# Expert weights fetched per sorted tile, and gate and value produced transposed

## The chip, the cores and the metric

One NeuronCore of a Trainium2 chip runs the whole program. The metric is the device time of one execution in microseconds (us). The core's engines are TensorE (PE, with its weight loads shown apart as PEld), VectorE (DVE), ScalarE (ACT), GpSimd (POOL) and SyncE (SP), which here only issues transfers. Each runs its own list of instructions in order and waits on semaphores.

## The reference, cut to what matters

Sixteen sequences of 512 tokens with 128 channels pass two layers. Layer 0 adds to `x` a causal attention with 16 heads of 64, and a block with its own attention (16 heads of 8) and a mixture of experts. Layer 1 adds a blockwise attention and a feed-forward part with rounded 4-bit values. The change touches only the mixture of experts of layer 0:

```
logits = h @ router_w                                  # 4 experts
expert_idx = argmax(logits)
for e in range(4):
    gate_raw, value = split(h @ expert_wv[e], 2)       # 128 -> 512 and 512
    y = gate_raw * sigmoid(gate_raw) * value @ expert_proj[e]   # 512 -> 128
    out += where(expert_idx == e, y, 0)
```

All is in float32, and every token goes through one expert only.

## The kernel before, in words

**The pipeline.** Sequences are independent, and the kernel works on up to four of them at once. One call of `run(i, nxt, nn, prv)` does the large attention and the experts of sequence `i`, the small attention of `nxt`, the first norms and projections of `nn`, and layer 1 of `prv`. There are 16 such iterations with an `i`, and some at both ends without one. In each, every engine walks through an order written out by hand (`ORDERS`), a list of steps; the function of a step waits for what it needs and issues its instructions. Since each engine's list is fixed, a late step holds up all that stands behind it in the list.

**The sort.** The router's choice is turned into a place for each token (`place`, on DVE): tokens are grouped by expert, each expert's group begins on a new tile of 128 rows, and there are at most `SORTED` = 7 such tiles. `expert_i` holds for each tile the number of its expert. POOL scatters the normed rows to `h_sorted` in memory, SP loads them back sorted (`load_sorted`, L640 to L642), and later POOL gathers the results from `y_sorted`.

**The experts.** The weights of all four experts lie in on-chip memory for the whole run: `wgv` (128 x 4 x 1024) and `wdn` (128 x 4 x 512), loaded before the loop. The step `sort` of TensorE transposes the seven tiles into `hsT` (L1615) and then loads the seven expert numbers into registers (L1618). For tile j there follow:
- `gate` j: one product, `hsT` tile times the 512 gate columns of the expert, chosen by the register (L1626), into bank 2 or 3.
- `value` j: the same with the 512 value columns (L1635), into bank 0 or 1.
- ACT takes the tanh of the gate (L895). DVE forms the gated half (L1187) and the product `ym` (L1198). Tokens lie on the partitions.
- `turn` j: TensorE transposes the four 128 x 128 pieces of `ym` (L1642), and ACT copies them out as `ymT` (L902).
- `down` j: four products that add up, `ymT` times the expert's `wdn` (L1648). ACT copies the result to `ysort` (L907).

When all seven are done ACT stores `ysort` (L913).

**What stands around it.** In the same stretch TensorE works on the exponentials of `nxt` (`exps`, L1723 and L1725; `attend`, L1744), the feed-forward part of `prv` (`gate1` L1868, `up1` L1873, `transpose_hq` L1882) and the projections of `nn` (`project`, L1683). Right before it come the transposition of the row maxima (`shift_rows`, L1711) with a small copy by SP (L659), and the output projection `ao` (L1659, 32 products). SP's list is, in each iteration: keep a copy of `xn`, load `xres`, load the sorted rows, load the next `xin` (L647), copy the maxima (L659), copy the split operands into `qst` and `kst` (`split`, L670, 18 copies), store the output (L681).

## Time and profile before

| what | us |
|---|---|
| median of three runs | 3374.2 |
| lowest and highest of them | 3372.18 and 3394.67 |
| profiled execution, its own time | 3380.11 |
| its span, first to last instruction | 3378.3 |

| engine | busy us | share of the span | instructions |
|---|---|---|---|
| PE | 2893.4 | 86% | 17423 |
| PEld | 1612.7 | 48% | 17423 |
| DVE | 2296.7 | 68% | 7719 |
| ACT | 1738.4 | 51% | 4252 |
| POOL | 870.8 | 26% | 1140 |

In a timeline a row gives the start in us, the length in us, the engine, the line and operation, the tiles written and read, the count of merged instructions, and in brackets the engine's idle time before it with what ended it; "issue" means that the profile shows nothing that it waited for. Lengths of matmuls overlap, so the pace is read from one start to the next.

### The profile page before, as it was taken

Reading aid. Unit: us, or ns where it says so; the run is one execution under the profiler, and the core shown is the slowest. Engines: PE = TensorE matmul, PEld = TensorE weight load, DVE = VectorE, ACT = ScalarE, POOL = GpSimd, SP = SyncE. Lnnn points to the kernel's source line nnn. Section 1 sums busy time; section 2 is a strip of 40 time slices with the busy share of each in tenths; the row PEclk is TensorE's granted clock in tenths of the full one; section 3 lists DMA queues with packets and bytes.
Section 4 is the critical chain, followed back from the end, with each engine's and each line's share of the span. In section 5 each row is a group of like instructions: output and inputs, shape, how many; then the busy total and the mean of one; then the engine's idle time right before and its main releaser. Section 6 shows DMA issues by size and latency. Waiting matters only on the chain.

```text
span 3378.3 us, 51928 instructions
## 1 busy us (share of the span) xinstructions
PE 2893.4 (86%) x17423; PEld 1612.7 (48%) x17423; DVE 2296.7 (68%) x7719; ACT 1738.4 (51%) x4252; POOL 870.8 (26%) x1140
## 2 busy tenths in 40 slices
PE   1589899898989899898989989898988989899854
PEld 1145455454645455463545545454554545454432
DVE  5565777767677777768777676776767677755442
ACT  1255555565555556555555555554555555455521
POOL 0010222323231232323122232312223232222323
PEclk7699899899989989999999999898999999899965
DMA  4130303020020303012030301103030110300000
GB/s 108 23 47 8 49 2 59 2 40 20 15 45 2 58 2 47 13 21 39 2 58 2 47 13 26 34 5 55 2 47 13 26 33 7 50 2 21 1 12 3
DMA packets 112907, 89.32 MB, mean 26 GB/s; under 512 B 11202, under 2 KB 107268, under 8 KB 112644
## 3 DMA queue, kind: packets, MB, share of 16 engines
q1 hardware_dynamic: 93956, 70.25, 13.1%
q0 software_dynamic: 4096, 8.40, 1.1%
q10 hardware_dynamic: 14592, 7.34, 0.8%
q8 instruction: 143, 2.34, 0.3%
q14 instruction: 120, 0.98, 0.1%
HBM read 27.05 MB, written 16.19 MB: 13 GB/s over the span
## 4 chain that ended last, share of the span: by engine, by line
PE 56%; DVE 13%; issue 8%; POOL 8%; DMA 7%; ACT 4%; SPq 4%; POOLq 0%; DVEq 0%; ACTq 0%
PE ps L1589 6%; PE ps L1824 5%; PE ps L1604 5%; PE ps L1659 4%; DMA yg<-y_sorted,place_i 4%; PE ps L1566 4%; DVE ps L1028 4%; PE ps L1723 4%; PE ps L1744 4%; POOL share_s L738 4%; PE ps L1705 3%; PE ps L1626 3%; PE ps L1635 3%; SPq L670 3%; PE ps L1648 3%
## 5 line engine op out<-in xcount | busy, mean ns | idle before, releaser
L1028 DVE CUSTOM_DVE_ANT_0 ps<-ps,causal_b 128x384 f32<-128x384 f32 (+3 forms) x2048 | 949.9, 519 | 256.7 <-PE ps L1705 172.3
L876 ACT ACTIVATE share_a<-ps,nma 128x128 f32<-128x128 f32 (+3 forms) x1024 | 531.9, 527 | 246.9 <-DVE nma L1028 242.3
L944 ACT ACTIVATE share_z<-ps 128x512 f32<-128x512 f32 (+1 forms) x704 | 370.7, 563 | 404.5 <-PE ps L1725 371.3
L721 POOL TENSOR_TENSOR vn<-va,rla 128x512 f32<-128x512 f32 x128 | 133.5, 1043 | 1010.9 <-DVE rla L1183 933.1
L1705 PE MATMUL ps<-kst,qst 96*128 96x128 bf16 (+3 forms) x1024 | 252.0, 329 | 86.0 <-DMA kst<-part 44.1
L1566 PE MATMUL ps<-xnTd,wkqT 128*128 128x512 f32 x512 | 284.3, 683 | 29.7 <-ACT share_a L876 29.7
L1589 PE MATMUL ps<-kq_odd 64*128 64x128 f32 (+3 forms) x1024 | 221.7, 515 | 100.5 <-ACT share_a L876 89.0
L1604 PE MATMUL ps<-share_a,vn 128*64 128x512 f32 (+3 forms) x2048 | 304.5, 439 | 0.4 <-POOL vn L721 0.4
L797 POOL TENSOR_TENSOR share_s<-share_s 128x352 f32<-128x352 f32 (+1 forms) x80 | 80.8, 1010 | 851.4 <-DVE share_s L1088 851.4
L1723 PE MATMUL ps<-qst,kst 99*128 99x512 bf16 (+3 forms) x1024 | 255.3, 304 | 13.0 <-ACT share_z L944 8.9
L1604 PEld LDWEIGHTS ps<-share_a,vn 128*64 128x64 f32 x2048 | 135.8, 137 | 199.4 <-issue 170.6
L1705 PEld LDWEIGHTS ps<-kst,qst 96*128 96x128 bf16 x1024 | 85.9, 101 | 263.9 <-issue 138.4
L1589 PE MATMUL ps<-share_g 64*128 64x128 f32 (+3 forms) x1024 | 206.0, 488 | 2.6 <-ACT share_a L876 0.7
L876 ACT ACTIVATION_READ_ACCUMULATOR share_a<-ps,nma 128x1 f32 x1024 | 205.5, 201 | 0.0
L1725 PE MATMUL ps<-low_b,ident_b 128*128 128x128 bf16 x1024 | 195.8, 220 | 0.0
L1824 PE MATMUL ps<-share_q,share_s 128*128 128x512 f32 x256 | 157.3, 698 | 40.3 <-ACT share_s L981 32.7
L1723 PEld LDWEIGHTS ps<-qst,kst 99*128 99x128 bf16 x1024 | 99.8, 98 | 162.7 <-ACT share_z L944 74.5
L1744 PE MATMUL ps<-share_z,vones 128*32 128x512 f32 (+3 forms) x2048 | 172.7, 442 | 1.4 <-ACT share_z L944 0.8
L1589 PEld LDWEIGHTS ps<-kq_odd 64*128 64x128 f32 x1024 | 81.3, 194 | 188.9 <-ACT share_a L876 119.2
L981 ACT COPY share_s<-ps 128x512 f32<-128x512 f32 x128 | 75.0, 586 | 184.0 <-PE ps L1826 184.0
L738 POOL TENSOR_TENSOR share_s<-share_s,rm 128x1024 f32<-128x1024 f32 x64 | 119.7, 1901 | 175.8 <-DVE rm L1391 175.8
L1566 PEld LDWEIGHTS ps<-xnTd,wkqT 128*128 128x128 f32 x512 | 99.8, 213 | 113.9 <-issue 79.2
(248 smaller groups left out, 5640.6 us busy)
## 6 DMA issues: line engine op xcount, KB each, us to landing
qst<-part SPq DMA_DIRECT2D x144, 128.0 KB
kst<-part SPq DMA_DIRECT2D x144, 128.0 KB
share_r<-h_sorted SPq DMA_DIRECT2D x16, 448.0 KB, 3.5
y_sorted<-share_a ACTq DMA_DIRECT2D x16, 448.0 KB, 3.0
xin<-in_L_attn_x SPq DMA_DIRECT2D x16, 256.0 KB, 3.9
xk<-xn SPq DMA_DIRECT2D x16, 256.0 KB, 15.5
xres<-in_L_attn_x SPq DMA_DIRECT2D x16, 256.0 KB, 13.0
out<-xn SPq DMA_DIRECT2D x16, 256.0 KB, 16.1
```

The lines of the kernel that those rows point to most:

```text
L738: nc.gpsimd.tensor_tensor(two, two, peak.unsqueeze(2).to_broadcast([P, 2 * NFB, FLASH]), ALU.subtract).then_inc(sub1_ready, 1)
L876: activation(pa[:, h % 4, OFF[t]:OFF[t] + P * (t + 1)], ps[:, b + k, 0:P * (t + 1)], ACT.Exp, bias=nma[:, h, t:t + 1], scale=-1.0, accum_o ...
L944: activation(pt[:, n % 2, h % 4:h % 4 + k, 0:wd], src, ACT.Exp, scale=SCALE_B)\
L1028: return v.tensor_tensor_reduce(out=at, in0=at, in1=causal_b[:, T - P * (t + 1):T], scale=-1.0, scalar=3e38, op0=ALU.add, op1=ALU.min, acc ...
L1566: ins = mm(ps[:, b + z, :], wkqT[:, z, 2 * DA * p:2 * DA * (p + 1)], xnTd[:, :], start=True, stop=True)
L1589: ins = mm(ps[:, b + k, 0:P * (t + 1)], kq[p % 2][rows, 0, tile(t)], kq[p % 2][rows, 1, 0:P * (t + 1)], start=True, stop=True)
L1604: ins = mm(ps[DA * k:DA * k + DA, 4, 0:P * (t + 1)], vn[:, h % 4, t, :], pa[:, h % 4, OFF[t]:OFF[t] + P * (t + 1)], start=(t == NT - 1), s ...
L1705: ins = mm(ps[:, b, o:o + wd], qst[0:SHIFT_ROW, h, tile(t)], kst[0:SHIFT_ROW, h, 0:wd], start=True, stop=True)
L1723: mm(ps[:, b, o:o + wd], kst[0:SHIFT_ROW + PARTS, h, tile(j)], qst[0:SHIFT_ROW + PARTS, h, j * P:T], start=True, stop=False)
L1725: ins = mm(ps[:, b, o:o + P], ident_b[:, :], low_b[:, :], start=False, stop=True)
L1744: ins = mm(ps[32 * k:32 * k + 32, 4, j * P:T], vones[:, c0:c0 + 32], pt[:, n % 2, k, 0:T - j * P], start=(j == 0), stop=(j == NT - 1))
L1824: mm(ps[:, 7, :], qbd[:, 2 * p:2 * p + 2, :].rearrange("c h q -> c (h q)"), k1T, start=True, stop=False)
```

## The change

The four resident experts are replaced by four buffers, each for one tile's expert. A host-side array `experts` holds for each expert 128 rows of 1536 numbers: gate, value, and the rearranged output weights. SP reads the expert's number of a tile into a register and issues one copy of 128 x 1536 numbers into buffer j mod 4: tiles 0 to 3 right after the load of the sorted rows, tiles 4 to 6 after the copy of the maxima, each when the `down` that used the buffer is done. The two expert loads before the loop fall away (`PREP_LOADS` 30 to 28). Each buffer has a semaphore (`slot0_loaded` to `slot3_loaded`) for which `gate` and `value` wait.

`gate` and `value` now take the weights as the stationary operand, 128 columns at a time, and `hsT` as the moving one: four products of 128 columns each, so the result comes out with the hidden dimension on the partitions, in the layout of `ymT`. DVE writes its product to `ymT` itself. The step `turn` is gone from TensorE and ACT with its semaphores, and is taken out of the lists; the order of all other steps is kept. `gate` j now waits for DVE's reading of the bank (`gate_read`), `down` for DVE's product (`moe_y`), and DVE's product of tile j for `down` of tile j-2.

```diff
+SLOTS = 4
+WROW = 2 * DFF + CHUNKS * C
...
-PREP_LOADS = 30
+PREP_LOADS = 28
...
-        wgv = sb("wgv", [C, EXPERTS, 2 * DFF])
-        wdn = sb("wdn", [P, EXPERTS, CHUNKS, C])
+        wexp = sb("wexp", [P, SLOTS, WROW])
...
-        ym = view(share_a, [P, 2, DFF], SORTED * P)
-        ymT = view(share_a, [P, 2, CHUNKS, P], SORTED * P + 2 * DFF)
+        ymT = view(share_a, [P, 2, CHUNKS, P], SORTED * P)
...
-                (wgv[:, :, :], w["L0_ffn_expert_wv"].rearrange("e c f -> c e f")),
-                (wdn[:, :, :, :], w["L0_ffn_expert_proj"].rearrange("e (k p) c -> p e k c", p=P)),
...
+                def load_experts(a, b):
+                    for j in range(a, b):
+                        if j >= SLOTS:
+                            sp.wait_ge(down_psum, count(i, DENSE["down_psum"], j - SLOTS + 1))
+                        elif prv is not None:
+                            sp.wait_ge(down_psum, count(prv, DENSE["down_psum"], SORTED))
+                        if j == 0:
+                            sp.wait_ge(placed, count(i, AHEAD["placed"], 1))
+                        chosen = sp.value_load(expert_i[0:1, j:j + 1], min_val=0, max_val=EXPERTS - 1)
+                        sp.dma_start(wexp[:, j % SLOTS, :], experts[bass.ds(chosen, 1), :, :].rearrange(
+                            "a p f -> p (a f)")).then_inc(slot_loaded[j % SLOTS], 16)
...
                 if i is not None:
                     load_sorted()
+                    load_experts(0, SLOTS)
                 if nn is not None:
                     load_x()
                 if nxt is not None:
                     shift_rows()
+                if i is not None:
+                    load_experts(SLOTS, SORTED)
...
-                def turn(j):
-                    act.wait_ge(yT_psum, count(i, DENSE["yT_psum"], j + 1))
-                    if j >= 2:
-                        act.wait_ge(down_psum, count(i, DENSE["down_psum"], j - 1))
-                    copy(ymT[:, j % 2, :, :].rearrange("p c t -> p (c t)"), ps[:, GATE_BANK[j % 2], :])\
-                       .then_inc(yT_ready, 1)
...
                     if j >= 2:
-                        dve.wait_ge(yT_psum, count(i, DENSE["yT_psum"], j - 1))
+                        dve.wait_ge(down_psum, count(i, DENSE["down_psum"], j - 1))
...
-                    for j in range(SORTED):
-                        expert[j] = pe.value_load(expert_i[0:1, j:j + 1], min_val=0, max_val=EXPERTS - 1)
...
                     elif j:
-                        pe.wait_ge(yT_ready, count(i, DENSE["yT_ready"], j - 1))
+                        pe.wait_ge(gate_read, count(i, DENSE["gate_read"], j - 1))
                     pe.wait_ge(hsT_ready, count(i, DENSE["hsT_ready"], j // NT + 1))
-                    mm(ps[:, GATE_BANK[j % 2], :], hsT[:, tile(j)],
-                       wgv[:, bass.ds(expert[j], 1), 0:DFF].rearrange("c a f -> c (a f)"),
-                       start=True, stop=True).then_inc(gate_psum, 1)
+                    pe.wait_ge(slot_loaded[j % SLOTS], count(i, DENSE[f"slot{j % SLOTS}_loaded"], 16 * (j // SLOTS + 1)))
+                    for c in range(CHUNKS):
+                        ins = mm(ps[:, GATE_BANK[j % 2], tile(c)], wexp[:, j % SLOTS, tile(c)], hsT[:, tile(j)],
+                                 start=True, stop=True)
+                    ins.then_inc(gate_psum, 1)
...
-                    mm(ps[:, VALUE_BANK[j % 2], :], hsT[:, tile(j)],
-                       wgv[:, bass.ds(expert[j], 1), DFF:2 * DFF].rearrange("c a f -> c (a f)"),
-                       start=True, stop=True).then_inc(value_psum, 1)
+                    for c in range(CHUNKS):
+                        ins = mm(ps[:, VALUE_BANK[j % 2], tile(c)], wexp[:, j % SLOTS, tile(CHUNKS + c)],
+                                 hsT[:, tile(j)], start=True, stop=True)
+                    ins.then_inc(value_psum, 1)
+
...
-                def turn(j):
                     pe.wait_ge(moe_y, count(i, DENSE["moe_y"], j + 1))
                     for c in range(CHUNKS):
-                        ins = tr(ps[:, GATE_BANK[j % 2], tile(c)], ym[:, j % 2, tile(c)], idn)
-                    ins.then_inc(yT_psum, 1)
-
-                def down(j):
-                    pe.wait_ge(yT_ready, count(i, DENSE["yT_ready"], j + 1))
-                    for c in range(CHUNKS):
                         ins = mm(ps[:, VALUE_BANK[j % 2], 0:C], ymT[:, j % 2, c, :],
-                                 wdn[:, bass.ds(expert[j], 1), c, :].rearrange("p a c -> p (a c)"),
-                                 start=(c == 0), stop=(c == CHUNKS - 1))
+                                 wexp[:, j % SLOTS, tile(2 * CHUNKS + c)], start=(c == 0), stop=(c == CHUNKS - 1))
                     ins.then_inc(down_psum, 1)
...
+    expert_in = _np.asarray(inputs["L0_ffn_expert_wv"])
+    expert_out = _np.asarray(inputs["L0_ffn_expert_proj"]).reshape(EXPERTS, CHUNKS, P, C).transpose(0, 2, 1, 3)
+    arrays["in_experts"] = _np.ascontiguousarray(
+        _np.concatenate([expert_in, expert_out.reshape(EXPERTS, P, CHUNKS * C)], axis=2))
+    experts = nc.dram_tensor("in_experts", (EXPERTS, P, WROW), F32, kind="ExternalInput").ap()
```

## Rows read from the trace of the kernel before

**Rows 1.** The page: engine's busy time and share; the chain that ended last, by engine.

```profile
PE 2893.4 (86%) x17423; PEld 1612.7 (48%) x17423; DVE 2296.7 (68%) x7719; ACT 1738.4 (51%) x4252; POOL 870.8 (26%) x1140
...
PE 56%; DVE 13%; issue 8%; POOL 8%; DMA 7%; ACT 4%; SPq 4%; POOLq 0%; DVEq 0%; ACTq 0%
```

**Rows 2.** Timeline of TensorE, expert stage of one iteration, 875 to 897 us.

```profile
875.50 1.07 PE L1626 MATMUL ps<-wgv,share_a 128*128 x2
876.41 1.02 PE L1635 MATMUL ps<-wgv,share_a 128*128 x2
877.27 0.60 PE L1642 MATMUL ps<-ident,share_a 128*128 128x128 f32 x4
...
879.80 1.05 PE L1648 MATMUL ps<-wdn,share_a 128*128 x8
880.69 1.02 PE L1683 MATMUL ps<-hc,wqk 128*128 128x512 f32 x2
...
896.32 1.02 PE L1626 MATMUL ps<-wgv,share_a 128*128 x2
```

**Rows 3.** Waits, whole run: who <- for whom: us in total, times, longest.

```profile
PE ps L1711 <- issue: 41.6, 15, 2.9
```

**Rows 4.** Line 1618, 850 to 857 us: durations in ns, first and last start.

```profile
L1618 PEldq TENSOR_LOAD <-expert_i x7: 294/301/307, 850.7 to 854.5; - x7
```

**Rows 5.** Timeline of all engines, same iteration, 852 to 870 us.

```profile
852.37 0.14 DVE L1028 DVE_READ_ACCUMULATOR2_ANT nmx<- 128x1 f32 x1
...
855.17 0.32 PE L1711 MATMUL ps<-ident,nmx 128*128 128x128 f32 x1 [2.77 <-issue]
...
855.33 8.98 PE L1659 MATMUL ps<-woT,share_z 128*128 128x128 f32 x64
855.63 0.28 DVE L1287 CAST share_h<-ps 64x128 bf16<-64x128 f32 x1 [1.98 <-PE ps L1711]
...
867.70 0.69 DVE L1187 SCALAR_TENSOR_TENSOR share_g<-share_g,ps 128x512 f32<-128x512 f32 x1 [0.75 <-ACT share_g L895]
...
868.30 1.11 DVE L1068 TENSOR_SCALAR xh<-xin,mv,ry 128x128 f32<-128x128 f32 x4
...
869.97 0.60 PE L1543 MATMUL ps<-ident,xh 128*128 128x128 f32 x4
```

**Rows 6.** Timeline of TensorE in iteration 0, 280 to 288 us.

```profile
280.06 0.33 PE L1711 MATMUL ps<-ident,nmx 128*128 128x128 f32 x1 [2.26 <-issue]
280.23 7.35 PE L1659 MATMUL ps<-woT,share_z 128*128 128x128 f32 x64
```

**Rows 7.** Windows: stretch, length, busy per engine, granted clock, DMA share, GB/s.

```profile
858.00:860.00 2.00, 2.00 (x12) 2.00 (x12) 1.93 (x7) 0.00 (x0) 1.06 (x1) 0.58 0.04 8
```

**Rows 8.** Chain of waits in order of time: start, length in us, what.

```profile
83.47 20.20 DMA kst<-part
...
877.44 0.44 PE ps L1642 x4
...
922.88 12.76 DMA yg<-y_sorted,place_i
```

**Rows 9.** Timeline of SP's issues and of VectorE, same iteration.

```profile
780.60 0.56 SPq L647 DMA_DIRECT2D xin<-in_L_attn_x  x1
...
858.77 0.86 DVE L1035 BATCH_NORM_STATS2 st<-xin 128x6 f32<-128x128 f32 x4
...
920.27 6.12 SPq L670 DMA_DIRECT2D qst<-part  x9
```

**Rows 10.** Windows as in rows 7: the prelude's loads.

```profile
12.00:28.00 16.00, 0.00 (x0) 0.00 (x0) 7.82 (x2) 0.00 (x0) 0.00 (x0) 1.00 0.96 290
```

**Rows 11.** Timeline of VectorE in the prelude, 14 to 29 us.

```profile
14.70 6.88 DVE L1116 MEMSET kst<- 32x8192 bf16 x1 [1.76 <-issue]
28.44 0.23 DVE L1118 CAST ident_b<-ident 128x128 bf16<-128x128 f32 x1 [6.86 <-DMA h_sorted<-share_r]
```

**Rows 12.** Line 1648, weight loads: minimum, median and maximum in ns.

```profile
L1648 PEld LDWEIGHTS ps<-wdn,share_a x896: 186/192/192, 296.3 to 3228.9; 128*128 128x128 f32 x180
```

More of the change, by code:

```diff
@@ L165 @@
         3), ("value", 0), ("exps", 4), ("transpose_xq",), ("gate", 1), ("exps", 5), ("exps", 6), ("value", 1),
-        ("transpose1",), ("exps", 7), ("exps", 8), ("turn", 0), ("gate1", 0), ("attend", 0, 0), ("attend", 0,
-        1), ("exps", 9), ("down", 0), ("exps", 10), ("gate", 2), ("value", 2), ("turn", 1), ("attend", 0, 2),
+        ("transpose1",), ("exps", 7), ("exps", 8), ("gate1", 0), ("attend", 0, 0), ("attend", 0,
+        1), ("exps", 9), ("down", 0), ("exps", 10), ("gate", 2), ("value", 2), ("attend", 0, 2),
         ("attend", 0, 3), ("exps", 11), ("exps", 12), ("up1", 0), ("down", 1), ("project", 0), ("exps", 13),
-        ("exps", 14), ("gate", 3), ("exps", 15), ("exps", 16), ("value", 3), ("exps", 17), ("turn", 2),
-        ("gate1", 1), ("exps", 18), ("exps", 19), ("attend", 1, 0), ("attend", 1, 1), ("exps", 20), ("down",
+        ("exps", 14), ("gate", 3), ("exps", 15), ("exps", 16), ("value", 3), ("exps", 17), ("gate1", 1), ("exps", 18), ("exps", 19), ("attend", 1, 0), ("attend", 1, 1), ("exps", 20), ("down",
         2), ("exps", 21), ("gate", 4), ("value", 4), ("attend", 1, 2), ("attend", 1, 3), ("exps", 22),
-        ("exps", 23), ("turn", 3), ("up1", 1), ("project", 1), ("exps", 24), ("exps", 25), ("down", 3),
-        ("gate", 5), ("transpose_hq", 0), ("value", 5), ("turn", 4), ("gate1", 2), ("exps", 26), ("exps", 27),
+        ("exps", 23), ("up1", 1), ("project", 1), ("exps", 24), ("exps", 25), ("down", 3),
+        ("gate", 5), ("transpose_hq", 0), ("value", 5), ("gate1", 2), ("exps", 26), ("exps", 27),
         ("down", 4), ("exps", 28), ("up1", 2), ("attend", 2, 0), ("exps", 29), ("gate", 6), ("exps", 30),
-        ("value", 6), ("transpose_hq", 1), ("turn", 5), ("exps", 31), ("exps", 32), ("attend", 2, 1),
-        ("attend", 2, 2), ("exps", 33), ("gate1", 3), ("down", 5), ("turn", 6), ("up1", 3), ("exps", 34),
+        ("value", 6), ("transpose_hq", 1), ("exps", 31), ("exps", 32), ("attend", 2, 1),
+        ("attend", 2, 2), ("exps", 33), ("gate1", 3), ("down", 5), ("up1", 3), ("exps", 34),
         ("exps", 35), ("down", 6), ("exps", 36), ("attend", 2, 3), ("exps", 37), ("exps", 38), ("turn_x",),
@@ L245 @@
 for _stream, _names in (
-        ("dense", "kq v scores norm z sort ao add_ao gate value turn down store_y gather"),
+        ("dense", "kq v scores norm z sort ao add_ao gate value down store_y gather"),
         ("early", "load_x ln0_stats ln0_root ln0_apply ln1_apply transpose1 conv project split"),
@@ L278, in walk, with build_layers @@
             steps[name](*args)
-def build_layers(nc, w, x, consts, out, h_sorted, y_sorted):
+def build_layers(nc, w, x, consts, experts, out, h_sorted, y_sorted):
     B = x.shape[0]
@@ L473, in build_layers @@
         down_psum = sem("down_psum")
-        yT_psum = sem("yT_psum")
-        yT_ready = sem("yT_ready")
+        slot_loaded = [sem(f"slot{k}_loaded") for k in range(SLOTS)]
         y_ready = sem("y_ready")
@@ L1008, in transpose_hq @@
                     copy(hqT[:, t, :], ps[:, 7, 0:3 * P]).then_inc(hqT_ready, 1)
-                steps = dict(kq=kq_evac, v=v_evac, scores=scores, z=z_evac, sort=sort, gate=gate, turn=turn, down=down,
+                steps = dict(kq=kq_evac, v=v_evac, scores=scores, z=z_evac, sort=sort, gate=gate, down=down,
                              store_y=store_y, turn_x=turn_x,
@@ L1194, in value @@
                     if j >= 2:
-                        dve.wait_ge(yT_psum, count(i, DENSE["yT_psum"], j - 1))
+                        dve.wait_ge(down_psum, count(i, DENSE["down_psum"], j - 1))
                     dve.wait_ge(value_psum, count(i, DENSE["value_psum"], j + 1))
                     dve.wait_ge(gate_read, count(i, DENSE["gate_read"], j + 1))
-                    v.scalar_tensor_tensor(out=ym[:, j % 2, :], in0=sg[:, j % 2, :], scalar=0.5,
+                    v.scalar_tensor_tensor(out=ymT[:, j % 2, :, :].rearrange("p c t -> p (c t)"), in0=sg[:, j % 2, :], scalar=0.5,
                                            in1=ps[:, VALUE_BANK[j % 2], :], op0=ALU.mult, op1=ALU.mult)\
@@ L1606, in values @@
                     ins.then_inc(zav_done, 1)
-                expert = {}
                 def sort():
@@ L1894, in run @@
                     kq=project_kq, v=value_side, scores=scores, z=values, sort=sort, gate=gate, value=value, ao=ao,
-                    turn=turn, down=down, turn_x=turn_x, rank=rank,
+                    down=down, turn_x=turn_x, rank=rank,
                     transpose1=transpose1, project=project, project_v=project_v, row_max=row_max, shift_rows=shift_rows,
@@ L1928 @@
     y_sorted = nc.dram_tensor("y_sorted", (SORTED * P, C), F32, kind="Internal").ap()
-    build_layers(nc, aps, aps["L0_attn_x"], consts, out, h_sorted, y_sorted)
+    build_layers(nc, aps, aps["L0_attn_x"], consts, experts, out, h_sorted, y_sorted)
     r = _run(nc, [arrays], core_ids=[0])
```

21 lines of the change are left out of this document (11 added, 10 removed).

## The prediction

> **What bounds the kernel now.** I read the page first, then the waits, then the timeline of one iteration in its middle, then the first 45 us. The page says that TensorE is busy for 86% of the span and holds 56% of the chain that ended last; no other engine more than 13% [rows 1]. So a microsecond taken off TensorE is worth having where TensorE is the one that ends last, and this has to be shown stage by stage.
>
> The expert stage lies in the stretch 855 to 911 us of that iteration, between the last row maxima and the fourth `up1`. The timeline of TensorE has no gap there that is worth naming: each product begins where the one before it ends [rows 2]. ScalarE, VectorE and GpSimd follow it. Ahead of the stretch stands the largest wait of TensorE that no engine explains: 41.6 us in 15 occurrences before the transpose of L1711, put down to "issue" [rows 3]. The sequencer's own records name it: seven loads of `expert_i` begin between 850.7 and 854.5 us, one each 0.63 us [rows 4], and the transpose starts one such step after the last, at 855.17, although the last maximum was read out at 852.51 [rows 5].
>
> **Part 1, the seven register loads leave TensorE.** The transpose then waits only for the maxima: 855.17 - 852.51 = 2.66, say 2.6 us earlier. What follows it on TensorE is the output projection L1659. It took 8.98 us here, but 7.35 us in iteration 0, where TensorE had idled 2.26 us ahead of it and not 2.77 [rows 5, 6]. The granted clock was 0.58 in a stretch of the slower one, between the two levels of 1.2 and 2.4 GHz [rows 7]. I take it that without the idle time the faster row holds: another 1.6 us. TensorE would come to the exponentials 4.2 us earlier.
>
> VectorE doesn't follow that far. It had idled 1.98 us before L1287, since it does part of its rounding first; this is what it gains. Then it works without a pause until it waits 0.75 us for ScalarE's tanh, which now comes earlier: 2.7 us together [rows 5]. TensorE's transpose of `xh` at 869.97 needs VectorE's four pieces, which end at 868.30 + 1.11 = 869.41. They will end at 866.7, so TensorE starts there at about 866.8 and not at 865.8. Of the 4.2 us, 3.2 are left. If the clock should not recover, 2.6 are left, so the sum hardly hangs on it.
>
> **Part 2, no turning step.** One turn holds TensorE 0.44 us in the chain [rows 8]; seven are 3.1 us. ScalarE's copy of it goes as well, with its wait. `down` now waits for VectorE's product itself, which is there earlier than the copy was, so nothing behind it on TensorE's queue gets later. The gate of tile j waits for VectorE's reading of bank j-2, which comes ahead of the copy it waited for. VectorE's product of tile j now waits for `down` of tile j-2; that stands ahead of the same tile's value product in TensorE's order, which VectorE needs anyway.
>
> **Part 3, gate and value as four products each.** Before, each is a product of 512 columns: 0.91 and 0.86 us to the next start. After, each is four products of 128 columns with four stationary tiles, which is just what `down` does today: 0.89 us [rows 2]. 
>
> **Part 4, the fetches.** Each is 128 x 1536 x 4 bytes = 768 KB, seven in an iteration. On SP's queue a fetch costs one register load (0.63 us, as on TensorE) and one issue, about 1.1 us together. Four are put behind the load of the sorted rows and ahead of `xin`. `xin` was issued at 780.60 and first read at 858.77 [rows 9]: 78 us of cover for four issues (4.4 us) and 3 MB. The prelude moved 290 GB/s [rows 10], which makes 11 us of it. The other three wait for the `down` of tiles 0 to 2, and behind them on SP's queue stands the first `qst` copy, at 920.27 [rows 9]. The third of these `down` stands ahead of the gate of tile 5 at 896.32 [rows 2], so 24 us lie between.
>
> Whether the last three land in time decides whether they are free. Tile 5 uses the buffer of tile 1: its `down` ends at 880.69, the gate of tile 5 starts at 896.32 [rows 2], 15.6 us, of which two turns go (0.9). 14.7 us are left. At the prelude's rate a fetch takes 2.7 us, 3.8 with its issue, and leaves 10.9 us for whatever a transfer takes at its two ends. At the slowest rate of the trace, the `kst` copies of 1152 KB in 20.2 us [rows 8], it takes 13.5, 14.6 with its issue. So it is covered at both ends, narrowly at the slow one. I take the fast end, since the prelude's loads are also long rows from memory, and cost the fetches at nothing. If that cover is gone, the gate of tiles 4 to 6 is late next.
>
> **Part 5, the prelude** loses the two expert loads, 3 MB of what all engines wait for. VectorE ended its last memset at 14.70 + 6.88 = 21.58 and went on at 28.44 [rows 11]. 3 MB at 290 GB/s are 10.8 us, more than that wait, so the memset is what ends last: 6.8 us, and not less than 4 if the small loads hold up.
>
> **Sum.** Per iteration 3.2 + 3.1 - 0.5 = 5.8 us. Iteration 0 has no clock to win back and a shorter wait: 2.2 + 3.1 - 0.5 = 4.8. The last, in which TensorE waits for other engines, is counted like the rest. 15 x 5.8 + 4.8 + 6.8 = 98.6, say 98 us. The profiled execution took 3380.1 us (span 3378.3 and 1.8 around it) and would take 3282. The median of the three runs is 3374.2, 5.9 less: **3276 us**.
>
> What comes after the stage moves with it: the gather is issued by GpSimd after the rounding that hangs on `up1`, and the copies into `qst` and `kst` by the end of the exponentials.
>
> **Rivals.**
> *Another engine takes over in the stage.* VectorE has little room between the first `up1` and the second. If TensorE, without turns, only waits for it or for ScalarE's order of steps, part 2 is lost: 16 x 3.1 = 50 us less gained, 3326 us. For it: several steps of ScalarE come just before TensorE needs them. Against it: ScalarE itself loses seven copies. 9%.
>
> *The fetches are late.* At the slow rate plus contention, 1 us for each of three tiles: 15 x 3 = 45 us less, 3321 us. It decides from 14.7 us per fetch on. 6%.
>
> *The time is taken back by transfers.* In each iteration the chain holds 12.76 us of the gather `yg` [rows 8], which shares the DMA engines with the `qst` copies. Were the end of that fixed by something that does not move with TensorE, only the prelude and the last iteration would stay: about 3362 us, no change. Against it: both are issued from this stage's own steps. 7%.
>
> *Slower: the weight loads come onto the path.* Place: the 14 gates and values of an iteration. A load is recorded with 192 ns [rows 12]. Twelve more per tile, unhidden, are 2.3 us, 112 tiles make 258 us; less the 98, 160 slower: 3436 us. It decides from 98 / 1344 = 73 ns exposed per load on. Against it: `down`. 3%. By the rule of the Trainium skill that part 3 names ("TensorE: Matmul & The Clock Gate") this is what would come.
>
> That the change would not do what it says is no case here: the loads, the copies and the products are gone from the code itself.
>
> **Numbers.** The forecast has 75% with its own range of 3250 to 3303: to the low side 1 us per iteration more (the second idle time of VectorE, or no cost of part 3) and ScalarE's relief in the last iteration; to the high side part 3 at half of its upper bound. To hold 8 in 10 the range goes to the first two rivals: 3250 to 3328. This kernel's runs tell 1% from no change. Faster by over 1%: the forecast and the first two rivals, 90%; within 1%: the third, 7%; slower 3%.
>
> **What would show it.** Right: no idle time before L1711, the projection at 7.2 to 7.4 us, eight short products for gate and value at 0.11 us each, no idle before the gates of tiles 4 to 6, VectorE's first cast in the prelude near 21.6 us. Wrong: a wait of TensorE on a fetch's semaphore, on VectorE's product in `down`, or on ScalarE's exponentials; gate and value over 1 us.

## The result, and the profile after

The changed kernel took **3263.3 us** (median of four runs, 3256.7 to 3268.0) against 3376.3 before, a ratio of 0.965 with an interval of 0.961 to 0.969: 113 us faster. The forecast was 3276 us with a range of 3250 to 3328. The profiled execution took 3256.7 us, its span is 3254.9, 123.4 less than in the trace before. The forecast's sum was 98.6, so 15 to 25 us more were gained than it held. Most of what follows is about that rest, and about whether the terms of the sum were right each by itself.

The page after, engines and chain, in the columns of [rows 1]:

```profile
PE 2820.6 (87%) x18319; PEld 1668.5 (51%) x18319; DVE 2293.7 (70%) x7719; ACT 1682.6 (52%) x4140; POOL 874.0 (27%) x1140
...
PE 51%; DVE 19%; issue 8%; POOL 8%; DMA 6%; ACT 4%; SPq 3%; POOLq 0%; DVEq 0%; ACTq 0%
```

TensorE lost 73 us of busy time, VectorE 3, ScalarE 56 (its copies). In the chain TensorE gave 5 points of share and VectorE took 6: the kernel is still bound by TensorE, but VectorE now ends last more often. (Line numbers moved: L1707 is the transpose of the maxima, L1655 the projection, L1627, L1638 and L1645 gate, value and down.)

The timeline of all engines in the iteration that answers to [rows 5], from the last maximum on (start, length, engine, line and operation, tiles; idle time before it in brackets):

```profile
819.33 0.14 DVE L1031 DVE_READ_ACCUMULATOR2_ANT nmx<- 128x1 f32 x1
819.52 0.33 PE L1707 MATMUL ps<-ident,nmx 128*128 128x128 f32 x1 [0.16 <-DVE nmx L1031]
819.69 7.31 PE L1655 MATMUL ps<-woT,share_z 128*128 128x128 f32 x64
...
820.64 0.28 DVE L1290 CAST share_h<-ps 64x128 bf16<-64x128 f32 x1
...
833.55 0.65 PE L1546 MATMUL ps<-ident,xh 128*128 128x128 f32 x4
```

The transpose now follows the last maximum within 0.05 us, where 2.66 us lay between in [rows 5]. The projection takes 7.31 us where it took 8.98, and VectorE's cast no longer has idle time before it. The clock over the projection stays at the upper of its two levels (windows in the columns of [rows 7], 1.00 is 2.4 GHz):

```profile
819.50:829.50 10.00, 9.98 (x86) 9.47 (x87) 9.25 (x31) 3.00 (x6) 3.60 (x3) 1.00 0.03 6
```

TensorE in the expert stage, to set against [rows 2]:

```profile
838.75 1.11 PE L1627 MATMUL ps<-share_a,wexp 128*128 128x128 f32 x8
839.69 1.06 PE L1638 MATMUL ps<-share_a,wexp 128*128 128x128 f32 x8
840.68 0.86 PE L1740 MATMUL ps<-share_z,vones 128*32 128x256 f32 x16
...
842.68 1.05 PE L1645 MATMUL ps<-wexp,share_a 128*128 128x128 f32 x8
843.57 1.02 PE L1679 MATMUL ps<-hc,wqk 128*128 128x512 f32 x2
...
858.54 1.06 PE L1627 MATMUL ps<-share_a,wexp 128*128 128x128 f32 x8
```

No turn stands between value and the next work. A gate of four products takes 0.94 us to the next start, 0.03 more than the 0.91 of [rows 2].

TensorE's waits (us in total, times, longest) that answer to [rows 3], and the one VectorE wait that changed most:

```profile
PE ps L1707 <- DVE nmx L1031: 3.0, 14, 0.9
...
PE ps L1627 <- DVE xacc L1221: 2.9, 13, 0.2
```

```profile
DVE xp L1375 <- DMA yg<-y_sorted,place_i: 13.6, 13, 3.3
```

The 41.6 us of "issue" are gone; a new wait of the second gate for VectorE's add, 0.2 us each, is all that came in the stage. Nobody waits for a fetch. VectorE waited 42.7 us for the gathered rows before and 13.6 after; the forecast had nothing on this.

SyncE's issues in the same iteration, and the fetches' time from issue to landing over the whole run:

```profile
749.42 3.70 SPq L648 DMA_DIRECT2D wexp<-in_experts  x4
753.17 0.69 SPq L654 DMA_DIRECT2D xin<-in_L_attn_x  x1
820.95 1.86 SPq L666 DMA_DIRECT2D qst<-share_h  x3
839.18 14.22 SPq L648 DMA_DIRECT2D wexp<-in_experts  x3
```

```profile
DMA to landing us min/median/max: 4.2/5.6/9.1
```

VectorE in the prelude, against [rows 11]:

```profile
14.71 6.88 DVE L1119 MEMSET kst<- 32x8192 bf16 x1 [1.77 <-issue]
21.63 0.23 DVE L1121 CAST ident_b<-ident 128x128 bf16<-128x128 f32 x1
```

**Where the time came from.** The timelines of both kernels cut into pieces at the last row maximum of an iteration, at VectorE's use of the gathered rows (`xp`), and at the last gather's issue. "Stage" is from the last maximum to the issue of the last gather; "landing" is from there to the start of `xp`. Gains in us, for the first trace of each kernel, and for the mean of two traces of each (the second ones are experiments 1 and 12):

| piece | forecast | first traces | mean of two |
|---|---|---|---|
| start to iteration 0's last maximum | 6.8 | 7.0 | 8.4 |
| iteration 0, stage (gather included) | 4.8 | 4.5 | 4.5 |
| iteration 0, behind `xp` | 0 | 5.0 | 4.4 |
| 13 iterations, stage | 75.4 | 77.2 | 74.7 |
| 13 iterations, landing of the gather | 0 | 29.1 | 24.9 |
| 13 iterations, behind `xp` | 0 | -19.7 | -24.8 |
| iteration 14, stage (gather included) | 5.8 | 6.6 | 6.6 |
| rest, with the last sequence's stage | 5.8 | 13.8 | 11.5 |
| sum | 98.6 | 123.4 | 110.1 |

The stage came out as forecast. What the sum didn't hold is the gather, which landed earlier and most of whose gain was lost again behind it, and the two ends. The experiments take the stage apart first, then these.

### The profile page after: what moved, and what is told of

Read it like the earlier page. It is cut to its first block, busy times and chain, and to the rows that moved or that the text cites. A ratio compares the mean times of both kernels' runs of the same rounds, so it can differ in the third digit from the quotient of the medians.

```text
span 3254.9 us, 53334 instructions
## 1 busy us (share of the span) xinstructions
PE 2820.6 (87%) x18319; PEld 1668.5 (51%) x18319; DVE 2293.7 (70%) x7719; ACT 1682.6 (52%) x4140; POOL 874.0 (27%) x1140
## 4 chain that ended last, share of the span: by engine, by line
PE 51%; DVE 19%; issue 8%; POOL 8%; DMA 6%; ACT 4%; SPq 3%; POOLq 0%; DVEq 0%; ACTq 0%
PE ps L1592 6%; PE ps L1607 5%; PE ps L1820 5%; DVE ps L1031 4%; PE ps L1740 4%; POOL share_s L748 4%; PE ps L1701 3%; PE ps L1569 3%; PE ps L1719 3%; DMA yg<-y_sorted,place_i 3%; SPq L677 3%; PE ps L1645 3%; PE ps L1627 2%; PE ps L1638 2%; PE ps L1836 2%
## 5 line engine op out<-in xcount | busy, mean ns | idle before, releaser
L1569 PE MATMUL ps<-xnTd,wkqT 128*128 128x512 f32 x512 | 266.5, 646 | 5.5 <-ACT share_a L886 5.5
L1582 PE MATMUL ps<-wvT,xnTd 128*128 128x128 f32 x1024 | 152.0, 296 | 0.0
```

Source lines behind the costliest of these rows:

```text
L1569: ins = mm(ps[:, b + z, :], wkqT[:, z, 2 * DA * p:2 * DA * (p + 1)], xnTd[:, :], start=True, stop=True)
```

## The experiments

All are edits of the changed kernel, but for the seventh and the last. They ran on three chips, on which the kernel before took 3375.0 us (runs 1 to 4), 3369.9 (5 to 8) and 3378.5 (9 to 12). Per run, of its one trace, over the 13 iterations in the middle (us): the stage (median), the landing of the last gather (mean), the stretch behind `xp` up to the next last maximum (mean), and the projection from its first to its last product (median); then the median of the whole, which is one execution in runs 1 and 12, two in runs 9 and 11, and four in the others.

| run | stage | gather | behind | projection | whole |
|---|---|---|---|---|---|
| before, first trace | 70.37 | 12.58 | 111.99 | 8.70 | 3376.3 |
| before again (12) | 70.36 | 12.55 | 112.36 | 8.70 | 3377.3 |
| changed, first trace | 64.59 | 10.34 | 113.50 | 7.04 | 3263.3 |
| changed again (1) | 64.61 | 10.96 | 114.66 | 7.04 | 3280.5 |
| loads back (2) | 68.07 | 10.16 | 114.22 | 8.70 | 3329.6 |
| turns on TensorE (3) | 67.33 | 10.50 | 113.68 | 7.04 | 3313.2 |
| turns and copies (4) | 67.36 | 11.25 | 113.66 | 7.04 | 3319.6 |
| one product (5) | 64.29 | 10.17 | 113.04 | 7.04 | 3260.6 |
| no fetch (6) | 64.59 | 12.30 | 112.71 | 7.04 | 3276.4 |
| before, no loads (7) | 67.03 | 12.54 | 112.10 | 7.04 | 3314.7 |
| prelude load back (8) | 64.59 | 10.21 | 113.89 | 7.04 | 3261.1 |
| four loads (9) | 64.61 | 10.40 | 113.77 | 7.08 | 3270.0 |
| three buffers (10) | 64.59 | 10.70 | 112.99 | 7.04 | 3273.7 |
| two buffers (11) | 96.63 | 10.09 | 114.42 | 7.04 | 3787.1 |

**1. The changed kernel again.** No edit.

> The changed kernel once more, unaltered, to see what in its trace belongs to the kernel and what to the one execution. In the first trace of it the stage from the shift transpose to the gathered sum took 74.6 us in nearly every iteration, the last gather landed 10.1 us after its issue (before: 12.6), and the slow-clock stretches outside the stage cost from 5.1 to 12.0 us per iteration. Theory (the stage is a sum of fixed terms, the clock outside it is not): the 74.6 and the 10.1 come again within 0.3 us in most iterations, the stretches fall on other iterations and the span differs by up to 10 us. Rival (all of it is the kernel's): every iteration repeats its time within 0.5 us, and the span of 3254.9 within 2.

Measured: 3280.5 us, span 3278.7, 23.8 longer than the first trace of the same program. The stage repeats to 0.02 us; the gather landed in 12.3 to 12.8 us in four of thirteen iterations, in 9.2 to 11.0 in the others (the first trace: one and twelve). The stretch behind `xp` took 1.2 us more on average, with 9.6 us lost to the lower clock level per iteration there (time at 1.2 GHz, halved), 7.9 in the first. So the theory holds; its bound of 10 us for the span was too tight. A single execution can't tell 10 us here, and the 15 to 25 us above the sum are of that size.

**2. The seven register loads back on TensorE.**

```diff
                     ins.then_inc(hs_psum, 1)
+                    for j in range(SORTED):
+                        pe.value_load(expert_i[0:1, j:j + 1], min_val=0, max_val=EXPERTS - 1)
```

> The changed kernel, with the seven register loads of expert_i put back on TensorE behind the transposes of the sorted rows; their values go unused. Theory (sum): the idle time of 2.7 us before the shift transpose comes back, the output projection grows from 7.3 to 9.0 us as the granted clock falls after the idle time, and VectorE's cap leaves 3.2 us per iteration: 15 x 3.2 + 2.2 = 50 us, 3313 us, a stage about 3.2 us longer. Second reading (the clock doesn't fall): 2.6 us per iteration, 41 us, 3304 us. Rival (the loads lay beside VectorE's work, the gain is the turns' and the clock's elsewhere): at most 1 us per iteration, below 3280 us.

Measured: 3329.6 us (3327.8 to 3340.2), stage 68.07, 3.48 more. The projection shows two forms. Timeline of TensorE in two iterations of this run:

```profile
1032.77 0.33 PE L1709 MATMUL ps<-ident,nmx 128*128 128x128 f32 x1 [2.81 <-issue]
1032.93 8.98 PE L1657 MATMUL ps<-woT,share_z 128*128 128x128 f32 x64
...
1223.79 0.32 PE L1709 MATMUL ps<-ident,nmx 128*128 128x128 f32 x1 [2.77 <-issue]
1223.95 7.35 PE L1657 MATMUL ps<-woT,share_z 128*128 128x128 f32 x64
```

The windows over these two projections (columns as in [rows 7]):

```profile
1032.80:1042.80 10.00, 10.00 (x74) 9.75 (x74) 8.79 (x32) 0.52 (x2) 3.59 (x3) 0.83 0.03 7
1223.80:1233.80 10.00, 10.00 (x87) 9.49 (x87) 8.77 (x32) 1.78 (x4) 3.59 (x3) 1.00 0.03 7
```

VectorE in the second of them:

```profile
1224.25 0.28 DVE L1290 CAST share_h<-ps 64x128 bf16<-64x128 f32 x1 [1.97 <-PE ps L1709]
```

After nearly the same idle time the clock fell in one and held in the other. Where it held (three of the thirteen), the stage grew by 1.94 us, not by the 2.66 that TensorE idled: VectorE waited 1.97 us for the transposed maxima and everything behind it hangs on VectorE. Where it fell, another 1.5 us came on top, and VectorE waited a second time, for ScalarE's tanh; where it held, it did not. VectorE's use of the tanh in the two iterations:

```profile
1045.33 0.69 DVE L1190 SCALAR_TENSOR_TENSOR share_g<-share_g,ps 128x512 f32<-128x512 f32 x1 [0.86 <-ACT share_g L905]
...
1235.39 0.68 DVE L1190 SCALAR_TENSOR_TENSOR share_g<-share_g,ps 128x512 f32<-128x512 f32 x1
```

The theory's size is right; its second reading, 2.6 us without the clock, is not. The rival (at most 1 us) is out.

**3. The turns back on TensorE, without ScalarE's copy.**

```diff
+                def turn(j):
+                    pe.wait_ge(moe_y, count(i, DENSE["moe_y"], j + 1))
+                    for c in range(CHUNKS):
+                        ins = tr(ps[:, GATE_BANK[j % 2], tile(c)], ymT[:, j % 2, c, :], idn)
...
```

`turn` goes back to its old places in the lists of TensorE, in run 4 in those of ScalarE as well.

> The changed kernel, with the four transposes per tile put back on TensorE at their old places; nobody reads what they write, and ScalarE's copy stays away. Theory (sum; TensorE's occupancy is the price): 0.44 us x 7 = 3.1 us per iteration, 16 x 3.1 = 49 us, 3312 us. Rival (what cost was the trip over ScalarE, the copy and its waits): TensorE has room, under 1 us per iteration, below 3280 us; then the run with the copy too shows the 49.

**4. The whole turning step back.**

```diff
+                def turn(j):
+                    act.wait_ge(yT_psum, count(i, DENSE["yT_psum"], j + 1))
...
+                    copy(ymB[:, j % 2, :, :].rearrange("p c t -> p (c t)"), ps[:, GATE_BANK[j % 2], :])\
+                       .then_inc(yT_ready, 1)
...
-                    pe.wait_ge(moe_y, count(i, DENSE["moe_y"], j + 1))
+                    pe.wait_ge(yT_ready, count(i, DENSE["yT_ready"], j + 1))
```

> The changed kernel, with the whole old turning step put back, transposes and ScalarE's copy with its waits; the copy goes to a spare buffer, and gate and down wait for it as before the change. Theory (sum): the copy lies beside TensorE's other products, so this is no slower than the run with the transposes alone: 49 us, 3312 us, within 5 us of it. Rival (the copy's wait counts): 0.2 us more for each tile whose down stands right behind, 7 x 0.2 x 16 = 22 us on top, 3334 us.

Measured: 3313.2 us (3293.0 to 3319.6) and 3319.6 us (3309.3 to 3326.6). The stages are 67.33 and 67.36 us: the transposes cost 2.74 us per iteration, ScalarE's copy 0.03. A turn in the third run, and the one wait of `down` for a copy in the fourth:

```profile
849.31 0.60 PE L1646 MATMUL ps<-ident,share_a 128*128 128x128 f32 x4
849.75 0.76 PE L1870 MATMUL ps<-wguT,share_s 128*128 128x352 f32 x2
```

```profile
PE ps L1663 <- ACT share_a L917: 0.2, 1, 0.2
```

From turn to next start it is the forecast's 0.44 us, but 0.39 of it reaches the stage's end: 2.74 / 7. The trip over ScalarE was hidden, as the theory says.

**5. Gate and value as one product each.**

```diff
-                    for c in range(CHUNKS):
-                        ins = mm(ps[:, GATE_BANK[j % 2], tile(c)], wexp[:, j % SLOTS, tile(c)], hsT[:, tile(j)],
-                                 start=True, stop=True)
-                    ins.then_inc(gate_psum, 1)
+                    mm(ps[:, GATE_BANK[j % 2], :], hsT[:, tile(j)], wexp[:, j % SLOTS, 0:DFF],
+                       start=True, stop=True).then_inc(gate_psum, 1)
```

> The changed kernel, but gate and value are again one product of 512 columns each, with the tile of sorted rows stationary and the fetched weights moving; the numbers then stand in the wrong layout for down, only the time is read. Theory (sum): 14 x 0.035 = 0.5 us per iteration less. The runs so far say the same from the other side: from the last row maximum to the gathered sum, the gather's own landing taken off, the stage took 70.37 us before and 64.59 after; the loads put back added 3.48, the turns 2.74, which leaves -0.44 for this part. So 64.1 us in place of 64.6, and some 7 us in all, 3256 us. Rival (part of the 12 more weight loads of a tile is exposed, and the other parts gave more than was measured): 1 us per iteration or more, 63.6 or below, under 3247 us.

Measured: 3260.6 us (3256.1 to 3263.6), stage 64.29: 0.30 us less. A gate and value in this run:

```profile
846.91 1.07 PE L1626 MATMUL ps<-wexp,share_a 128*128 128x512 f32 x2
847.82 1.02 PE L1635 MATMUL ps<-wexp,share_a 128*128 128x512 f32 x2
```

0.91 us to the next start against 0.94 in four products. The twelve more weight loads of a tile, 192 ns each by [rows 12], cost 0.02 us per product group in the stage. That is less than the theory's 0.5 us and far from the rival's 1 us. The whole can't tell 5 us, the stage can. (Gate and value then stand in the wrong layout for `down`; only the time is read.)

**6. No fetches.**

```diff
                 if i is not None:
                     load_sorted()
+                if i == (0, 0):
                     load_experts(0, SLOTS)
...
-                if i is not None:
-                    load_experts(SLOTS, SORTED)
...
-                    pe.wait_ge(slot_loaded[j % SLOTS], count(i, DENSE[f"slot{j % SLOTS}_loaded"], 16 * (j // SLOTS + 1)))
+                    pe.wait_ge(slot_loaded[j % SLOTS], 16)
```

(The wait changes in `gate` and in `value`.)

> The changed kernel without its fetches, but for the four of the first sequence: all later tiles use what lies in the buffers (wrong experts, same shapes), and SyncE neither loads the numbers nor copies. Theory (the fetches cost nothing): stage 64.6 us, 3263 us within the 12 us that two executions of the changed kernel differ by. Rival 1 (contention): xin, whose landing went from 3.9 to 8.8 us, and the copies of the stacks come earlier without them, 1 us or more per iteration, under 3247 us. Rival 2 (the fetches are what lets most gathers land in 10.1 us and not in 12.6, as in the kernel before): the gather takes 12.6 in every iteration, 2.2 us each, some 28 us slower, 3291 us.

Measured: 3276.4 us (3266.4 to 3282.2), stage 64.59, the changed kernel's to 0.02 us. The fetches cost nothing in the stage. But the gather behaves as the second rival says: 12.3 to 13.2 us in eleven of thirteen iterations. VectorE's wait for it:

```profile
DVE xp L1374 <- DMA yg<-y_sorted,place_i: 39.3, 14, 3.9
```

That rival's time, 28 us, did not follow: the whole is 13 us above the changed kernel's first four runs and 4 below its fifth. The stretch behind `xp` was 0.8 to 2.0 us shorter than in the two traces of the changed kernel. On the same chip, run 8, which keeps the fetches, took 3256.7 to 3263.6 us, and none of its executions reaches this run's lowest: without the fetches the kernel is not faster, as the first rival has it, and perhaps some 15 us slower.

**7. The kernel before, without the register loads.**

```diff
-                        expert[j] = pe.value_load(expert_i[0:1, j:j + 1], min_val=0, max_val=EXPERTS - 1)
+                        expert[j] = j % EXPERTS
```

> The kernel before, without the seven register loads on TensorE: tile j takes expert j mod 4 (wrong experts, same shapes), everything else as it was, resident weights and turns too. Theory (sum): part 1 alone, 3.2 us by the forecast and 3.5 by the run with the loads put back, so the stage falls from 70.4 to 66.9 us, the output projection runs in 7.0 and not 8.8 us from its first to its last product, and the whole takes 50 to 60 us less, 3315 to 3325 us. Rival (the loads cost that much only behind the fetches): under 1 us per iteration, above 3359 us. The gather lands in 12.6 us here if the fetches or the new array in memory are what changed it, in 10.1 in most iterations if the loads were.

Measured: 3314.7 us (3307.2 to 3332.4), 55 below the kernel before on the same chip (3369.9); stage 67.03, 3.34 less. Part 1 alone does half of the change's work, with resident weights as with fetches. The transpose waits for the maxima alone, and the gather stays slow:

```profile
PE ps L1711 <- DVE nmx L1028: 3.0, 14, 0.9
```

```profile
DVE xp L1372 <- DMA yg<-y_sorted,place_i: 42.2, 13, 3.6
```

**8. 3 MB more in the prelude.**

```diff
+                (wexp[:, 0:2, :], experts[0:2, :, :].rearrange("e p f -> p e f")),
+                (wexp[:, 2:4, :], experts[2:4, :, :].rearrange("e p f -> p e f")),
```

> The changed kernel, with 3 MB of expert weights loaded again before the loop, into the four buffers (which the first fetches overwrite). Theory (sum): VectorE's memset no longer ends last, 6.8 us later for all, VectorE's first cast back near 28.4 us, 3270 us; nothing else moves. Rival (the loads go on beside other work): the cast stays at 21.6, no difference.

Measured: 3261.1 us (3256.7 to 3263.6). VectorE's first cast:

```profile
26.55 0.23 DVE L1123 CAST ident_b<-ident 128x128 bf16<-128x128 f32 x1 [4.96 <-DMA h_sorted<-share_r]
```

4.9 us later than without, not 6.8, and the last maximum of iteration 0 comes 3.3 us later than in the first trace after. That second figure says little: it lies at 268.2 to 274.2 us in the traces of the changed kernel and its other edits, and here at 274.1. The loads are on the path (the rival's 21.6 is out), but these cost less than the two that were removed. They have longer rows in memory, 6 KB against 4 KB and 512 bytes; whether that is why wasn't tested. In the whole 5 us can't be seen.

**9. Four of the seven register loads.** As in the second run, with `range(4)`.

> The changed kernel with four of the seven register loads back on TensorE: idle time of some 0.8 us before the shift transpose in place of 2.7. With all seven back the stage grew by 3.48 us where the clock fell after the idle time, but by 1.93 in the three iterations where it didn't, which is VectorE's idle time before it reads the transposed maxima (1.97). Theory (VectorE rounds first, so the first 0.7 us of TensorE's idle time cost nothing, and the clock holds after a short one): stage 64.6 to 64.8 us, projection 7.04 us from first to last product, no difference in the whole. Rival 1 (each load costs its share): 4/7 of 1.93, stage 65.7. Rival 2 (any idle time here drops the clock): projection 8.7 us, stage 66 or more.

Measured: 3272.5 and 3267.6 us, stage 64.61. One iteration:

```profile
1016.35 0.32 PE L1709 MATMUL ps<-ident,nmx 128*128 128x128 f32 x1 [0.81 <-DVE nmx L1031]
1016.51 7.35 PE L1657 MATMUL ps<-woT,share_z 128*128 128x128 f32 x64
```

0.8 to 1.0 us of idle time before the transpose in each of the thirteen iterations cost nothing in the median stage; the clock held each time. Both rivals are out. The first 0.7 us of TensorE's idle time (2.66 - 1.94) lie beside VectorE's rounding, and only what exceeds them was for the change to win.

**10. Three buffers.**

```diff
-SLOTS = 4
+SLOTS = 3
...
```

(In this run and the next the counts of the buffers' semaphores follow.)

> The changed kernel with three buffers in place of four: tiles 3 to 6 are fetched when the down of tile j-3 is done. In the changed kernel a fetch behind a down lands 4.2 us after its issue, and its issue begins 0.7 us after the down. From the end of down j-3 to the start of gate j its trace has 6.5, 8.5, 6.6 and 6.3 us for tiles 3 to 6. Theory (the cover holds from 5.0 us on): no wait of TensorE on a fetch, stage 64.6 us, 3263 us within 12, gather in 10.1. Rival (fetches one behind the other on SyncE's queue, and beside other transfers, take the 5.6 us of the median or more): 0.5 to 1 us for each of four tiles, stage 66.6 to 68.6, 3295 to 3325 us.

Measured: 3273.7 us (3260.0 to 3286.4), stage 64.59. TensorE's waits for fetches in the whole run:

```profile
PE ps L1627 <- DMA wexp<-in_experts: 4.5, 3, 2.3
```

Three waits, at the two ends of the run, where less work lies between the tiles; none in the middle. A cover of 6.3 us was enough for a fetch of 5.0 (0.7 from the `down` to its issue, 4.2 to its landing).

**11. Two buffers.**

```diff
-SLOTS = 4
+SLOTS = 2
...
```

> The changed kernel with two buffers: tiles 2 to 6 are fetched when the down of tile j-2 is done, and gate j comes 0.3, 1.2, 0.3, 0 and 2.1 us after that down in the changed kernel. This is the rival of late fetches, brought about on purpose. Theory (what isn't covered of 5.0 us is waited out by TensorE, nothing else runs meanwhile as its order is fixed): 4.7 + 3.8 + 4.7 + 5.0 + 2.9 = 21 us per iteration, stage 86, and 16 x 21 = 337 us in all, 3600 us; with the clock falling in these waits up to 5 us more per iteration, 3680 us. Rival (the other work of the stage takes the place): under 10 us per iteration, below 3425 us.

Measured: 3787.1 us, 524 slower than the changed kernel. TensorE's waits for fetches, and three products of one iteration:

```profile
PE ps L1627 <- DMA wexp<-in_experts: 343.0, 80, 5.2
```

```profile
503.09 1.74 PE L1627 MATMUL ps<-share_a,wexp 128*128 128x128 f32 x8 [4.56 <-DMA wexp<-in_experts]
504.63 1.91 PE L1638 MATMUL ps<-share_a,wexp 128*128 128x128 f32 x8
508.63 1.05 PE L1645 MATMUL ps<-wexp,share_a 128*128 128x128 f32 x8
```

The waits are what was forecast for this run: 343 us against 337, 21.4 per iteration against 21. But the stage grew by 32.0. The window over one stage has a granted clock of 0.86; that over the same stage of the changed kernel has 1.00:

```profile
479.00:575.60 96.60, 74.42 (x545) 56.27 (x549) 48.15 (x111) 36.87 (x78) 18.62 (x20) 0.86 0.15 50
```

```profile
446.60:511.40 64.80, 63.59 (x545) 47.43 (x549) 48.34 (x110) 36.44 (x78) 18.81 (x20) 1.00 0.16 50
```

The same 545 matmuls keep TensorE busy for 74.4 us and not 63.6, 10.8 us more. After a wait of 4.56 us the eight matmuls of a gate take 1.54 us to the next start, and not 0.94. Half of the waits' own length came on top through the clock; the theory had allowed a quarter.

**12. The kernel before again.** No edit.

> The kernel before once more, unaltered, to see which of the differences outside the stage are the kernel's. In its first trace the stage without the gather took 70.37 us, the gather 12.6 in all thirteen middle iterations, and the stretch behind the last gathered sum but one 301.5 us with 80 us lost to the slow clock there, where the changed kernel had 287.6 twice with 70 lost. Theory (stage and gather are the kernel's, the clock in the tail is the execution's): 70.4 and 12.6 again, the tail anywhere from 291 to 302. Rival (the tail's clock is the kernel's too): 301.5 within 1 us.

Measured: 3377.3 us, span 3375.5; stage 70.36, gather 12.55, TensorE's wait as in [rows 3]:

```profile
PE ps L1711 <- issue: 41.5, 15, 2.9
```

The tail was 296.7 us with 74.1 lost to the lower clock, between the bounds: the theory holds. Windows over the last sequence's attention, from `xp` to the last projection, before, before again and changed:

```profile
3076.80:3187.60 110.80, 92.97 (x471) 45.06 (x469) 60.87 (x232) 62.47 (x169) 35.32 (x51) 0.89 0.02 7
```

```profile
3078.80:3184.50 105.70, 87.56 (x471) 44.06 (x469) 61.19 (x232) 62.47 (x169) 35.31 (x51) 0.95 0.03 8
```

```profile
2967.10:3071.90 104.80, 86.13 (x472) 43.10 (x471) 61.00 (x231) 62.36 (x169) 35.30 (x51) 0.97 0.11 38
```

The same work in 110.8, 105.7 and 104.8 us, in the order of the clock. Nor is the 104.8 the changed kernel's own: from `xp` to the projection, a stretch that the edits leave alone, runs 5 and 6 took 112.6 us and runs 3 and 8 104.8.

## Why the prediction was right or wrong

**The mechanism and the sum.** The stage's gain of 5.8 us per iteration was forecast at 5.8 and came at 5.78 (70.37 - 64.59). That the two agree so closely is luck: part 1 came out larger than its term, part 2 smaller, and part 3 cost less. It can be closed from the runs: loads 3.34 (taken from the kernel before) or 3.48 (put back into the changed one), turns 2.74, one product against four -0.30, together 5.78 to 5.92. In the whole, the loads' removal gave 55 us (run 7) and the rest of the change 45 (run 2 against before on its chip), where 50 and 48 follow from the forecast's terms.

**Part 1, forecast 3.2.** Right as to the place, the cap by VectorE and the faster projection (7.2 to 7.4 us forecast, 7.31 shown). The step that failed is the split of it: "If the clock should not recover, 2.6 are left, so the sum hardly hangs on it." It hangs on it by nearly half: 1.9 us without the clock, 3.5 with it. The forecast had counted VectorE's second idle time, 0.75 us before L1187 in [rows 5], as one that earlier work of ScalarE would remove in any case. Run 2 shows that the second idle time is itself the clock's: where the clock held it is not there, and VectorE is 1.94 us late throughout.

**Part 2, forecast 3.1.** Measured 2.74; the term was 0.05 us per tile too large. That the copy of ScalarE lies beside other work was right (0.03 us).

**Part 3, forecast -0.5.** Measured -0.30 in the stage, -0.03 us per gate at the next start. Four of the fourteen products stand ahead of the transpose of `xh`, whose time VectorE sets, so about ten should count: 10 x 0.03, which fits. By the rule of the Trainium skill ("TensorE: Matmul & The Clock Gate", section "The mechanism" of the part on packing small matmuls, a little ahead of the section that the prediction names), that a weight load overlaps running matmuls only where its row group differs, the loads would have been paid. The same page's section "Step-by-step: what each phase is for" lets a load also be pulled ahead into a background buffer. Run 5 and the trace after agree with the latter: the tiles take all rows, and of six more loads of 192 ns per gate 0.03 us show.

**Part 4, forecast nothing.** Right: no wait on a fetch, and the stage is the same to 0.02 us without them. The cover was worked out as 14.7 us for tile 5; in the trace after its `down` ends at 843.73 (842.68 + 1.05) and the gate starts at 858.54, 14.8 us. The fetch takes 5.0 of it. The slow bound of 14.6 us was far off; three buffers would still do (run 10). How late fetches would have gone is run 11, and there the forecast's habit of pricing a wait at its own length would have missed a third of the cost.

**Part 5, forecast 6.8.** VectorE's cast came at 21.63, as forecast, 6.8 us earlier than in the first trace before and 6.2 earlier than in the second (27.87). The last maximum of iteration 0 came 7.0 us earlier, but it varies by some 6 us between traces of edits that leave the prelude alone. Putting back a load of the same size showed 4.9, so 6.8 is the price of those two loads, not of 3 MB.

**What the sum had missed.** Three things, all outside the stage.
- *The gather.* It landed in 10.1 us in most iterations and not in 12.6: 1.6 to 2.2 us per iteration. It is the forecast's third rival turned round: the transfers gave instead of taking. Without fetches the 12.6 are back in eleven of thirteen iterations (run 6), and the kernel before keeps them in twelve without its loads (run 7), so the early landing goes with the fetches. By what mechanism was not tested: the `qst` copies start 1.2 us after the first gather in both kernels, and both landings occur in one run.
- *The stretch behind it* took 1.5 to 2.3 us longer in the changed kernel. Gather and stretch together lie at 123.2 to 125.6 us in all fourteen traces, and at 124.6 to 125.0 in the four with the late gather, while the gather alone goes from 10.1 to 12.6. So most of what the gather gives is lost again. How is not shown; the lower clock moves about in this stretch from execution to execution (run 1).
- *The two ends.* Iteration 0 behind its stage gained 4 to 5 us and the last sequence 6 to 8 beyond the forecast. The first of these is the execution's and not the kernel's: that stretch took 111.0 and 112.3 us in the changed kernel, but anything from 111.5 to 118.8 in its edits, against 116.0 and 116.2 before. The last sequence has no chain of `xh` behind the projection: there TensorE wins its whole idle time (2.5 us) and the projection's clock (9.01 to 7.31 us), which the forecast had counted "like the rest". The remainder goes with the clock in the attention and is the execution's too (run 12).

The two rivals that would have been slower than the forecast but faster than before, and the third, did not occur; nor did the slower one.

## What to carry to other kernels

Price an idle time of the bounding engine twice: once by what the next engine in the chain can use of it, found by that engine's own idle time at the same place, and once by what the clock does behind it. The median of a stage that is cut at fixed events repeats to 0.02 us where the whole varies by 10 to 20, so small terms are measured in the stage. A sum over such a stage holds well, and what the run gains beyond it has to be looked for between the stages, in a second execution first.

## What the runs showed of the hardware

- Register loads of 0.63 us each [rows 4] between two transposes hold TensorE: seven leave 2.8 us of idle time, four 0.8. After the idle time of seven (2.2 to 2.9 us) the granted clock fell to 1.2 GHz during the projection in 38 of 45 cases in three traces (both of before, run 2), and after that of four in none. Its length does not tell the cases apart: in run 12 the clock held after 2.90 and 2.91 us and fell after 2.92.
- 343 us of waits, 4.3 us each on average, took 524 us from the run (11): the matmuls behind them ran slower.
- A fetch of 768 KB in rows of 6 KB landed 4.2 us after its issue at best, 187 GB/s with both its ends, and 9.1 at most (trace after). The three that are issued alone, behind a `down`, take 4.2 to 5.9, the four in a row 5.2 to 9.1.
- An indirect gather beside copies has two landing times, about 10 and 12.6 us behind its last issue, and changes between them within a run.
